# Residual of a group transposed one group ahead, and both attention logit terms summed by TensorE, in a two-layer graph attention kernel

## The diff under test

The residual of group g now goes to the bank of group g - 1, whose sum has been read by then (group 0 goes to bank 7, once the weights kept there have been used), and TensorE issues it one group earlier. The transposes that overwrite such a bank wait until VectorE has added the residual that lay in it (`rows_sb`, a semaphore that also takes over an earlier count). The small weight matrix gets four more columns, the sum of its two halves, so `next_hw` leaves source term, target term and their sum in bank 7, 12 columns a block. VectorE adds the edge term to the sum straight from PSUM and copies only the target term; `ncol` is no longer written there. Making the extra columns takes one more VectorE step in each layer's `attend`.

```diff
+    HS = 3 * H
-        Wx = sb("Wx", [P, P + H2])
+        Wx = sb("Wx", [P, P + HS])
+        def added(l, g):
+            return -(-NB // 2) + l * NG + g + 1
+        def residual_bank(g):
+            return bank(g - 1 if g else 7)
...
             def residual(l, g):
-                pe.wait_ge(S("summed"), l * NG + g + 1)
+                if g == 0:
+                    pe.wait_ge(S("msg"), (l + 1) * MSGS)
+                else:
+                    pe.wait_ge(S("summed"), l * NG + g)
                 for j in range(min(4, NB - 4 * g)):
-                    mm = pe.matmul(bank(g)[:, j * P:(j + 1) * P], nodes[0][:, 4 * g + j, :], ident[:, :], start=True, stop=True)
+                    mm = pe.matmul(residual_bank(g)[:, j * P:(j + 1) * P], nodes[0][:, 4 * g + j, :], ident[:, :], start=True, stop=True)
                 mm.then_inc(S("resid"), 1)
             def normed_T(k, g):
                 pe.wait_ge(S("normed"), k * NG + g + 1)
+                if k > 0:
+                    pe.wait_ge(S("rows_sb"), added(k - 1, min(g + 1, NG - 1)))
...
             def next_hw(l, g):
                 pe.wait_ge(S("gT"), l * NG + g + 1)
+                if l > 0 and g == 0:
+                    pe.wait_ge(S("rows_sb"), added(l - 1, 0))
...
-                    mm = pe.matmul(bank(7)[:, b * H2:(b + 1) * H2], nodes[0][:, b, :], Wx[:, P:P + H2], start=True, stop=True)
+                    mm = pe.matmul(bank(7)[:, b * HS:(b + 1) * HS], nodes[0][:, b, :], Wx[:, P:P + HS], start=True, stop=True)
...
             def finish(k):
                 if k == 0:
                     y_group(0)
+                else:
+                    residual(k - 1, 0)
                 for i in range(NG + 2):
...
-                    if k > 0 and i < NG:
-                        residual(k - 1, i)
+                    if k > 0 and i < NG - 1:
+                        residual(k - 1, i + 1)
...
# VectorE, attend
-                v.tensor_reduce(Wx[:, P:P + H2]..., AX.X, ALU.add).then_inc(S("Wx"), 1)
+                step(v.tensor_reduce(Wx[:, P:P + H2]..., AX.X, ALU.add))
+                v.tensor_tensor(Wx[:, P + H2:P + HS], Wx[:, P:P + H], Wx[:, P + H:P + H2], ALU.add).then_inc(S("Wx"), 1)
# VectorE, finish
                             v.wait_ge(S("resid"), l * NG + i + 1)
                             c.wait(m2)
-                            m2 = did(v.tensor_tensor(m, m, got, ALU.add))
+                            v.tensor_tensor(m, m, residual_bank(i)[:, 0:n * P].rearrange("p (b f) -> p b f", f=P), ALU.add).then_inc(S("rows_sb"), 1)
...
# VectorE, attention_steps
                 v.wait_ge(S("hwp"), l * NG + g + 1)
-                m = did(v.tensor_copy(ncol[:, blocks, :], got))
-                yield
-                c.wait(m)
-                m2 = did(v.tensor_copy(nst[:, blocks, 0:H], ncol[:, blocks, H:H2]))
-                m = did(v.tensor_tensor(a3, ncol[:, blocks, 0:H], ncol[:, blocks, H:H2], ALU.add))
-                yield
-                c.wait(m)
-                m = did(v.tensor_tensor(a3, a3, mae[:, blocks, l * H:(l + 1) * H], ALU.add))
-                yield
-                c.wait(m)
+                m = did(v.tensor_tensor(a3, got[:, :, H2:HS], mae[:, blocks, l * H:(l + 1) * H], ALU.add))
+                did(v.tensor_copy(nst[:, blocks, 0:H], got[:, :, H:H2]))
+                yield
+                c.wait()
                 v.scalar_tensor_tensor(nst[:, blocks, H:H2], a3, 0.2, a3, ALU.mult, ALU.max).then_inc(S("nst"), 1)
...
# VectorE, after finish(l)
-                step(v.tensor_copy(a3, ncol[:, :, 0:H]))
+                step(v.tensor_copy(a3, bank(7)[:, 0:NB * HS].rearrange("p (b h) -> p b h", h=HS)[:, :, 0:H]))
```

More of the change, by code:

```diff
@@ L767, in _ @@
                 n = min(2, NB - 2 * g)
-                act.wait_ge(S("z_sb"), g + 1)
+                act.wait_ge(S("rows_sb"), g + 1)
                 act.activation(zt[:, 2 * g:2 * g + n, :], zt[:, 2 * g:2 * g + n, :], ACT.Relu).then_inc(S("z_relu"), 1)
@@ L1084, in _ @@
                 if g >= 2:
-                    pe.wait_ge(S("z_sb"), g - 1)
+                    pe.wait_ge(S("rows_sb"), g - 1)
                 for j in range(min(2, NB - 2 * g)):
@@ L1241, in attend @@
                 step(v.tensor_tensor(at2, at2, bc(Wx[:, 0:P], 1, [P, 2, P]), ALU.mult))
-                v.tensor_reduce(Wx[:, P:P + H2].rearrange("p (a h) -> p a h", a=2), at2.rearrange("p a (h c) -> p a h c", c=C),
-                                AX.X, ALU.add).then_inc(S("Wx"), 1)
+                step(v.tensor_reduce(Wx[:, P:P + H2].rearrange("p (a h) -> p a h", a=2), at2.rearrange("p a (h c) -> p a h c", c=C),
+                                     AX.X, ALU.add))
+                v.tensor_tensor(Wx[:, P + H2:P + HS], Wx[:, P:P + H], Wx[:, P + H:P + H2], ALU.add).then_inc(S("Wx"), 1)
             def borders(b):
@@ L1406, in finish @@
                             run(root, 1)
-                            c.wait(m2)
+                            v.wait_ge(S("rows_sb"), added(l, i))
                             m4 = did(v.tensor_scalar(m, m, -10.0, 10.0, ALU.max, ALU.min))
@@ L1441, in attention_steps @@
                 n = blocks.stop - blocks.start
-                got = bank(7)[:, 4 * g * H2:4 * g * H2 + n * H2].rearrange("p (b h) -> p b h", h=H2)
+                got = bank(7)[:, 4 * g * HS:4 * g * HS + n * HS].rearrange("p (b h) -> p b h", h=HS)
                 a3 = a3r[:, :].rearrange("p (b h) -> p b h", h=H)[:, blocks, :]
                 v.wait_ge(S("hwp"), l * NG + g + 1)
-                m = did(v.tensor_copy(ncol[:, blocks, :], got))
+                m = did(v.tensor_tensor(a3, got[:, :, H2:HS], mae[:, blocks, l * H:(l + 1) * H], ALU.add))
+                did(v.tensor_copy(nst[:, blocks, 0:H], got[:, :, H:H2]))
                 yield
-                c.wait(m)
-                m2 = did(v.tensor_copy(nst[:, blocks, 0:H], ncol[:, blocks, H:H2]))
-                m = did(v.tensor_tensor(a3, ncol[:, blocks, 0:H], ncol[:, blocks, H:H2], ALU.add))
-                yield
-                c.wait(m)
-                m = did(v.tensor_tensor(a3, a3, mae[:, blocks, l * H:(l + 1) * H], ALU.add))
-                yield
-                c.wait(m)
+                c.wait()
                 v.scalar_tensor_tensor(nst[:, blocks, H:H2], a3, 0.2, a3, ALU.mult, ALU.max).then_inc(S("nst"), 1)
@@ L1805, in _ @@
                     v.tensor_tensor(zt[:, 2 * g:2 * g + n, :], bank(2 + g % 2)[:, 0:n * KV].rearrange("p (b f) -> p b f", f=KV),
-                                    bc(b1, 1, [P, n, KV]), ALU.add).then_inc(S("z_sb"), 1)
+                                    bc(b1, 1, [P, n, KV]), ALU.add).then_inc(S("rows_sb"), 1)
                 if g >= 2:
```

## What the kernel has to compute

```python
def gat_conv(x, src, dst, edge_attr, W, att_src, att_dst, W_edge, att_edge, bias):
    ...
    h = (x @ W).reshape(n, HEADS, C)             # 4 heads of 32
    a_src = (h * att_src).sum(-1)
    a_dst = (h * att_dst).sum(-1)
    ...
    alpha = leaky_relu(a_src[src] + a_dst[dst] + a_edge, 0.2)   # the self loop adds a_src + a_dst + mean edge term
    ...
g = gat_conv(h, src, dst, tw, ...) + h                           # the residual
g = elu(layer_norm(clip(g, -10.0, 10.0), n1_w, n1_b))
g2 = gat_conv(g, src, dst, tw, ...) + g
return elu(layer_norm(clip(g2, -10.0, 10.0), n2_w, n2_b))
```

## Where the time went without the edit

| | |
|---|---|
| median of 3 runs | 2143.72 us (2141.71 to 2144.57) |
| the profiled execution's own time | 2145.13 us |
| its span in the trace | 2143.4 us |
| granted TensorE clock, mean | 0.809 of full speed |
| TensorE busy | 1481.6 us (69%) |
| VectorE busy | 1392.9 us (65%) |
| ScalarE busy | 686.4 us (32%) |
| GpSimd busy | 1410.1 us (66%) |
| chain that ended last, by engine | POOL 50%, PE 18%, issue 18%, DMA 7%, DVE 5% |

### One profiled run, no edit

One profiled execution on the slowest core, in us unless ns is written; L12 is line 12 of the kernel. 1 busy time (PEld: TensorE's weight loads), 2 busy tenths in 40 slices (PEclk: granted clock), 3 DMA queues, 4 the chain that ended last, 5 costly groups with the idle time before them and its releaser, 6 DMA issues.

```text
span 2143.4 us, 33705 instructions
## 1 busy us (share of the span) xinstructions
PE 1481.6 (69%) x9666; PEld 1108.6 (52%) x9667; DVE 1392.9 (65%) x3911; ACT 686.4 (32%) x1017; POOL 1410.1 (66%) x1497
## 2 busy tenths in 40 slices
PE   5978878878886895656740787865656605888654
PEld 2644433434332894555630777754555504777653
DVE  5835434334344988569987677746689877777557
ACT  2323333333333862357731100000477602000004
POOL 1357777777774700477777777777577777777772
PEclk9999989999998996666555999986556557999975
DMA  4986555555557762045552422221355524222211
GB/s 119 366 294 201 171 163 152 167 160 159 167 150 207 261 216 73 8 144 143 142 127 64 145 53 52 54 53 26 94 145 140 146 74 149 77 53 54 54 41 31
DMA packets 155816, 273.10 MB, mean 127 GB/s; under 512 B 31497, under 2 KB 99874, under 8 KB 147135
## 3 DMA queue, kind: packets, MB, share of 16 engines
q1 hardware_dynamic: 100658, 153.38, 22.5%
q0 software_dynamic: 53344, 114.46, 20.1%
q10 hardware_dynamic: 1722, 4.07, 0.8%
HBM read 194.33 MB, written 77.45 MB: 127 GB/s over the span
## 4 chain that ended last, share of the span: by engine, by line
POOL 50%; PE 18%; issue 18%; DMA 7%; DVE 5%; ACT 2%; SPq 1%; POOLq 0%; DVEq 0%; ACTq 0%
POOL ring L629 37%; POOL ring L566 10%; PE ps L1059 5%; DMA ring<-kv_table,idx 2%; DMA v_spill<-ring 2%; PE ps L933 2%; PE ps L1002 1%; PE ps L973 1%; PE ps L962 1%; POOL al L636 1%; PE ps L894 1%; POOL ncol L606 1%; PE ps L1122 1%; PE ps L936 1%; DMA ring<-rate_d 1%
## 5 line engine op out<-in xcount | busy, mean ns | idle before, releaser
L629 POOL DMA_INDIRECT ring<-row_table,srcT x832 | 803.5, 966 | 253.6 <-issue 253.6
L1044 PE MATMUL ps<-ring,wk 128*128 128x128 f32 x3328 | 451.4, 292 | 162.9 <-DVE wk L1921 152.1
L1044 PEld LDWEIGHTS ps<-ring,wk 128*128 128x128 f32 x3328 | 413.0, 200 | 201.1 <-issue 200.3
L566 POOL DMA_INDIRECT ring<-kv_table,idx x416 | 394.4, 948 | 128.8 <-issue 122.4
L1921 DVE TENSOR_SCALAR wk<-iota,relbT 128x256 f32<-128x256 f32 x832 | 276.7, 379 | 154.2 <-PE ps L1044 152.5
L1162 PE MATMUL ps<-A,oh 128*128 128x100 bf16 x2496 | 209.3, 271 | 121.3 <-ACT oh L817 101.5
L1162 PEld LDWEIGHTS ps<-A,oh 128*128 128x128 bf16 x2496 | 189.0, 135 | 141.4 <-issue 108.4
L1681 DVE COPY ring<-ps 8x512 f32<-8x512 f32 x103 | 69.9, 679 | 243.7 <-PE ps L962 243.7
L1847 DVE TENSOR_REDUCE weights<-wk 128x800 f32 (+1 forms) x104 | 163.9, 1576 | 0.1
L1002 PEld LDWEIGHTS ps<-ring 128*128 128x128 f32 x832 | 109.6, 205 | 100.7 <-issue 100.7
L842 ACT ACTIVATE ps<-weights 128x512 f32<-128x512 f32 (+1 forms) x8 | 4.1, 515 | 478.7 <-DVE ring L1910 478.7
(11 more groups left out here) (315 smaller groups left out, 2091.2 us busy)
## 6 DMA issues: line engine op xcount, KB each, us to landing
v_spill<-ring SPq DMA_DIRECT2D x26, 1024.0 KB, 5.7
ring<-v_spill SPq DMA_DIRECT2D x26, 1024.0 KB
src<-lo_d SPq DMA_DIRECT2D x104, 256.0 KB
kv_table<-ring SPq DMA_DIRECT2D x16, 1024.0 KB, 4.5
ring<-row_table,srcT POOLq DMA_INDIRECT x832, 2.5
kv_table<-node SPq DMA_DIRECT2D x8, 1024.0 KB, 5.7
ring<-kv_table,idx POOLq DMA_INDIRECT x440, 5.5
starts_d<-node SPq DMA_DIRECT2D x2, 1664.0 KB
```

The costliest lines, as they stand in the source:

```text
L566: pool.indirect_dma_start(kv_buf[h][:, j, :], None, kv_table, bass.IndirectOffsetOnAxis(ap=idx[:, h * SUP + j:h * SUP + j + 1], axis=0)).t ...
L629: pool.indirect_dma_start(rows[:, s, j, :], None, row_table[l], bass.IndirectOffsetOnAxis(ap=srcT[:, (half * RS + s) * SUP + j:(half * RS ...
L1044: mm = pe.matmul(acc[:, ds(block * P + half * P, P)], onehot[:, half * P:(half + 1) * P], row, start=False, stop=True, skip_group_check=True)
```

## Timing with the edit

Change in run time: -0.30%.

The kernel after takes 2137.86 us (median of 7 runs, 2134.67 to 2140.82), against 2144.44 us for the kernel before in the same series (median of 7, 2141.71 to 2147.41): a ratio of 0.9970, 95% interval 0.9958 to 0.9981, or 4 to 9 us less. The profiled executions span 2143.4 us before and 2135.0 us after.

A forecast was written before the change was run, and what follows sets the result against it. Between finish stages GpSimd's row fetches were taken to bound the kernel, so finish-stage savings move the end. Savings of 4.4 + 2.7 + 0.8 = 7.9 us took 2143.7 to 2136 us, range 2131 to 2141.

The forecast's parts named there:

- the row fetches between the stages are a constant: Between the three finish stages: GpSimd's back-to-back row fetches are untouched, so time lost by finish(0) or finish(1) moves the end equally.
- fetches out of step with the slots that they refill: Row fetches: the shifted start adds 2% to 966 ns over 832 fetches, 16 us, ending at 2152 us; slower had chance 0.06.
- the sum predicted: Whole kernel: 4.4 us in finish(1), 2.7 us in finish(2) and 0.8 us from the logit steps, 7.9 us.
- the residual's loop in the first GAT layer's finish: finish(1): residual leaves the loop, 8.29 to 7.31 us; 1.0 us for about three groups plus 1.4 us, 4.4 us.
- the last finish: finish(2): VectorE's wait before the residual's add goes, 0.56 us in three groups, about 1.3 us in the first; 2.7 us net.
- the logits' two ends: Ends of finish(0) and finish(1): four dependent steps become two, about 0.4 us each time, 0.8 us in all.
- the group that opens after the shares land: finish(1), first group after the fetched shares land: VectorE no longer waits out the whole residual, about 1.4 us.
- the next limit: finish(1): VectorE's own work of a group lies just under the remaining loop of 7.31 us.

## Afterwards

### Why the prediction was right

**The main cause.** Forecast were 2136 us, between 2131 and 2141; measured were 2137.86 us. Most of the gain of 6.6 us in the medians (interval of the ratio 0.9958 to 0.9981) is the wait of VectorE for the residual's matmuls, which turn the residual back into rows in the finish stage that ends each GAT layer; the lighter logit steps add about 1 us. The wait was 10.7 us over 14 groups in the kernel before; in the kernel after VectorE does not wait for them at all. Not all of it was worth time: 3.1 us lay in the first two groups of each of the two stages, and the third group then waited for the fetched attention shares 1.62 and 1.43 us instead of 0.24 and 0.16 us. With the residual's half of the change alone the kernel took 0.9973 of the time before (0.9962 to 0.9984), and the two stages became shorter by 4.6 and 2.9 us, as much as with the whole change (4.4 and 2.85 us); of the 4.6 us about 0.6 us came from one more group at TensorE's higher clock. With the logits' half alone it took 0.9995 (0.9986 to 1.0004), with the wait still there, 6.4 and 4.5 us in the two stages.

**Which stages move the end.** The prediction said that the row fetches between the stages are a constant and that each microsecond lost by a finish stage moves the end. That held: the fetch stretches measured 552.1 and 548.5 us before, 550.8 and 549.2 us after, with 966 ns a fetch both times, so the risk that it named, fetches out of step with the slots that they refill, did not come true. The stages alone add up to 7.9 us, the sum predicted, but that it met to a tenth is partly luck: the residual's loop in the first GAT layer's finish gave 3.9 us where 4.4 were forecast, the last finish 2.85 instead of 2.7 us, and the logits' two ends 0.6 and 0.5 us instead of 0.4 us each. Among the five kernels traced the first fetch stretch differs by 2.7 us and the second by 4.4 us, with no link to the change to be seen, so a single trace or a median of a few runs can miss the 7.9 us by a microsecond or two in either direction, as the medians' 6.6 us and the traces' 8.4 us do.

**The loop of the first GAT layer's finish.** Predicted: the loop falls to transpose, ScalarE, activation and next weights, 7.31 us instead of 8.29 us, 1.0 us in each of three steady groups and 1.4 us in the group that opens after the shares land, 4.4 us, and 0.4 us for the logits' tail. Measured from that group to the first fetch of layer 2: 4.37 us in all, of which 3.9 us are the loop. Where the clock was the same, the loop fell from 8.3 to 7.3 us as forecast. The first group was mis-sized: the prediction let VectorE wait out 1.4 us there, its wait for the residual in the kernel before was 1.03 us, and the group gave 1.1 us. The three next gave 1.02, 1.53 and 0.23 us. The unevenness is the clock: a stretch at TensorE's higher level sat in the third of those groups before (7.55 us instead of 8.3), and in the second after (6.72 us). In this group of the kernel after the chain of waits runs through VectorE's own steps from end to end, so VectorE is the next limit, just under the loop, as the prediction had it. The prediction left out that one group's next weights already ran faster; that the mean of the three, 0.93 us, is close to the 1.0 us forecast is luck, as each kernel happened to have one such stretch.

**The last finish.** Predicted: 0.56 us in each of three groups and 1.3 us in the first, less a few tenths, 2.7 us. Measured: 0.46, 0.66 and 0.63 us and 1.08 us, 2.85 us. The first group was mis-sized here too: VectorE's wait for the residual in it had been 0.98 us, not 1.3 us. The chain now runs through VectorE's own work from group to group, at 6.9 to 7.1 us, as the prediction had it.

**The logits.** Predicted: 0.4 us at the end of each of the first two finishes, from four dependent steps turned into two. Measured from the end of TensorE's matmul to GpSimd's first store of that group: 1.39 to 0.76 us in the first, 1.19 to 0.78 us in the second. The first of the two was mis-sized: before, its copy of the target term took 0.42 us, where the prediction had read the steps of the second stage, in which that copy took 0.17 us. Read from PSUM, the sum costs VectorE no more than from SBUF (0.17 us both ways), so nothing was paid back for it.

**What was credited to the order, and what to the bank.** The prediction said only that the residual, issued a group ahead, runs while ScalarE works. With the new bank but the residual issued at its old place the kernel took 0.9974 of the time before (0.9964 to 0.9984), and gave two thirds of the gain in the last finish (1.9 of 2.85 us): a bank that is already read out lets the residual of the first group run beside VectorE's opening steps, without waiting for the sum, and lets the weights of the others load behind the transposes, 0.25 us a group. The order adds what is left there, 0.9 us: the residual is then no longer behind a transpose that itself waits for VectorE and ScalarE. In the first GAT layer's finish the bank alone gave the first group's 1.1 us (6.49 us instead of 7.58 us, as with the whole change) and nothing in the one steady group that the clock left alone (8.30 us, 8.25 and 8.35 us before): the residual there already ran right behind the transposes, and only the order takes it out of the loop. The Trainium skill, Perfetto Trace Analysis, section Matmuls, says that independent matmul groups should rotate through different PSUM banks so that reading one out overlaps the next group's matmuls; this case agrees for the 1.9 and 1.1 us that the other bank alone gave, and shows that the place of the matmul in TensorE's order matters as well. The Trainium skill, TensorE: Matmul & The Clock Gate, section Architectural detail, says that TensorE can pull weight loads ahead of matmuls in flight; the trace agrees: with the other bank alone, the residual's first weight load began 0.42 us before the transposes ahead of it ended.

**What stays open.** That the order carries the steady groups of the first GAT layer's finish rests on one group of one trace, because TensorE's clock rose in the two others. Why the higher clock falls in this group or that is not shown.

### What to carry to other kernels

In a software pipeline, follow the chain around one group and ask of each matmul on it whether its inputs were ready a group earlier; if only its output bank held it, give it a bank that is already read out and issue it ahead, and price the gain by the loop that the pipeline's drain (its last groups, when that matmul has run out) shows without it. Where stages alternate with a stretch bound by something else, a gain in any stage counts in full, but the stretch's own scatter (here up to 4.4 us) hides gains of that size: compare stage lengths, not totals, and single groups only where TensorE's clock was the same. Small dependent VectorE steps pay only where a stage ends on them.

### What the runs showed of the hardware

TensorE's granted clock rose and fell within a stage of some 50 us. The kernel before, busy time, granted clock, DMA share and GB/s of three stretches of 4 us (windows of TensorE):

```profile
1508.00:1512.00 4.00, 4.00 (x21) 0.50 0.03 3
1512.00:1516.00 4.00, 1.94 (x15) 0.93 0.26 71
1516.00:1520.00 4.00, 3.88 (x17) 0.50 0.03 3
```

The 0.93 is a mean over both levels. At 0.50 of full speed, the 1.2 GHz level, a pair of next-weights matmuls took 0.77 us, and at the higher level, 2.4 GHz, 0.47 us. TensorE had been busy for all of the 4 us before the rise, but in the same kernel it was also busy for all of 1500 to 1504 us and the next stretch stayed at 0.50. Which group gets the faster stretch changed from kernel to kernel and shortened single groups by 0.6 to 1.0 us, about as much as the effect studied.

VectorE read a small PSUM operand nearly as fast as an SBUF one: the copy of 128x100 values before the three-way split took 256 ns from SBUF in the kernel before and 261 ns from PSUM in the kernel after.
